# Applying the first norms' weight and offset at the eviction of the transposed tile, not inside the projection weights

## The edit

`take_xn_t` multiplies by `ln_w` and adds `ln_b` (one value for each partition, since the tile is transposed there) while it evicts the tile from PSUM, for both layers. The products of offset and weights on TensorE, their eviction, the additions to the biases and the scaling of all weights on VectorE are gone, and with them the buffers for them; the projections' biases are read from where they were loaded. The load of `consts` (with the identity) is issued before the weights of layer 0, and 17 instead of 16 warm-up matmuls stand at the start. `weights0` is now called `condition` and lacks the copy to `ln_b_wide`.

```diff
...
             return Signal(sem(name), per_batch)
-        consts = sb("consts", [P, 2 * P + B + 2])
+        consts = sb("consts", [P, 2 * P + B])
         ident = consts[:, 0:P]
         block_diag = consts[:, P:2 * P]
         sum_batches = consts[:, 2 * P:2 * P + B]
-        sum_sides = consts[:, 2 * P + B:2 * P + B + 2]
         ident_bf = sb("ident_bf", [P, P], BF16)
         w_qv0 = sb("w_qv0", [P, KT, 2 * D])
         w_k0 = sb("w_k0", [P, KT, D])
...
         pair = lambda k: cols[:, k:k + 2 * KT].rearrange("p (i f) -> p i f", f=KT)
         ln_w, ln_b, ln2_w, ln2_b = (pair(2 * KT * k) for k in range(4))
         b_emb = cols[:, 16:24].rearrange("p (i o) -> p i o", o=4)
-        bias_col_in = cols[:, 24:30].rearrange("p (i f) -> p i f", f=KT)
+        bias_col = cols[:, 24:30].rearrange("p (i f) -> p i f", f=KT)
         cond = cols[:, 30:46].rearrange("p (c b) -> p c b", b=B)
-        ln_b_wide = sb("ln_b_wide", [P, 2, KT, P])
-        bias_col = sb("bias_col", [P, 3, KT])
         vec = sb("vec", [P, 5 * D])
-        bias_qv0_in = vec[:, 0:2 * D]
-        bias_v1_in = vec[:, 2 * D:3 * D]
+        bias_qv0 = vec[:, 0:2 * D]
+        bias_v1 = vec[:, 2 * D:3 * D]
         bias_out = vec[:, 3 * D:5 * D].rearrange("p (i d) -> p i d", i=2)
-        bias_qv0 = sb("bias_qv0", [P, 2 * D])
-        bias_v1 = sb("bias_v1", [P, D])
         cond_tanh = sb("cond_tanh", [P, TE // P, B])
         cond_t = sb("cond_t", [P, TE // P, 32])
         emb = sb("emb", [P, 2, 4, B])
...
         w_emb = [v.rearrange("p (c n) -> p c n", c=TE // P) for v in (
             qk[:, :, :, :].rearrange("p f s t -> p (f s t)"),
             qk_part[:, 0:2, :, :, :].rearrange("p a f s t -> p (a f s t)").bitcast(F32))]
-        cond_part, bias_part = tanh_h, half_h[:, 0, 0:D]
+        cond_part = tanh_h
         mask1_wide = qk_rest[0:B, :, :, :].rearrange("p f s t -> p (f s) t")
         mask1_rows, mask1_rest = mask1_wide[:, 0, :], mask1_wide[:, 1:4, :]
         q_stack = sb("q_stack", [P, H1, T], BF16)
...
         loads = ("cols", "ident", "x_first", "w_k0_qv0", "vectors", "masks", "w_qkv1", "w_emb", "w_out", "x_rest")
         loaded = {name: sem(f"loaded_{name}") for name in loads}
-        s_tanh_c, s_cond_t, s_wide, s_ident_bf = sem("s_tanh_c"), sem("s_cond_t"), sem("s_wide"), sem("s_ident_bf")
-        s_bias0_ps, s_weights0, s_bias1_ps, s_setup = sem("s_bias0_ps"), sem("s_weights0"), sem("s_bias1_ps"), sem("s_setup")
+        s_tanh_c, s_cond_t = sem("s_tanh_c"), sem("s_cond_t")
+        s_ident_bf = sem("s_ident_bf")
+        s_emb_ps, s_setup = sem("s_emb_ps"), sem("s_setup")
         s_setup_pool, s_setup_dve = sem("s_setup_pool"), sem("s_setup_dve")
         s_zeros = sem("s_zeros")
-        s_bias1_read = sem("s_bias1_read")
+        s_emb_read = sem("s_emb_read")
         s_last = sem("s_last")
         s_part_ps, s_part = sem("s_part_ps"), sem("s_part")
         s_mask_parts, s_mask_kept = sem("s_mask_parts"), sem("s_mask_kept")
...
         OUT_BANKS = (4, SIDE)
-        WARM_START, WARM_NORM, WARM_PARTS, WARM_EARLY, WARM_LAST_NORM, WARM_LAST_TANH = 16, 4, 6, 5, 16, 8
+        WARM_START, WARM_NORM, WARM_PARTS, WARM_EARLY, WARM_LAST_NORM, WARM_LAST_TANH = 17, 4, 6, 5, 16, 8
...
             load("cols", cols[:, :], a["cols"])
             load("x_first", x[:, 0, :, :], a["x"][0].rearrange("(n p) d -> p n d", p=P))
+            load("ident", consts[:, :], a["consts"])
             load("w_k0_qv0", w_k0[:, :, :], rows(a["L0_cond_Wk"]))
             load("w_k0_qv0", w_qv0[:, :, 0:D], rows(a["L0_cond_Wq"]))
             load("w_k0_qv0", w_qv0[:, :, D:2 * D], rows(a["L0_cond_Wv"]))
-            load("ident", consts[:, :], a["consts"])
             load("vectors", vec[:, :], a["vectors"].rearrange("(a n) -> a n", a=1).to_broadcast([P, 5 * D]))
             load_mask(0)
             load("masks", by_batch[:, 8:16, :], a["mask_cols"])
...
             def take_xn_t(layer, b, f, bank):
                 act.wait_ge(tp_ready[2 * layer].sem, tp_ready[2 * layer].at(b, f + 1))
-                nc.scalar.copy(xn_t[layer][:, f, :], ps[:, bank, :]).then_inc(xnt_ready[layer].sem, 1)
+                nc.scalar.activation(xn_t[layer][:, f, :], ps[:, bank, :], ACT.Identity, bias=ln_b[:, layer, f:f + 1],
+                                     scale=ln_w[:, layer, f:f + 1]).then_inc(xnt_ready[layer].sem, 1)
             def modulate(layer, b, f, bank):
...
                 for i in range(2):
                     act.wait_ge(s_part_ps, i + 1)
                     nc.scalar.copy(cond_part[:, i, :], ps[:, 6 + i, :]).then_inc(s_part, 1)
-                act.wait_ge(s_part_ps, 3)
-                nc.scalar.copy(bias_part, ps[:, 5, 0:D]).then_inc(s_part, 1)
                 for j in range(2):
                     a_half(b, j)
...
             nc.vector.memset(zeros[:, :], 0.0).then_inc(s_zeros, 1)
-            def weights0():
+            def condition():
                 dve.wait_ge(loaded["cols"], 16)
-                nc.vector.tensor_copy(ln_b_wide[:, :, :, :], ln_b[:, :, :].unsqueeze(3).to_broadcast([P, 2, KT, P])
-                                      ).then_inc(s_wide, 1)
                 dve.wait_ge(s_tanh_c, 1)
                 link(nc.vector.memset(cond_t[:, :, :], 0.0))
                 now = cond_t[:, :, 0:B]
                 link(nc.vector.scalar_tensor_tensor(now, cond_tanh[:, :, :], 1.0, cond, ALU.add, ALU.mult))
                 nc.vector.tensor_scalar(now, now, 0.5, None, ALU.mult).then_inc(s_cond_t, 1)
-            def gains(layer, weights):
-
-                for f in range(KT):
-                    for wt in weights:
-                        last = nc.vector.tensor_scalar(wt[:, f, :], wt[:, f, :], ln_w[:, layer, f:f + 1], None, ALU.mult)
-                return last
-
-            def biases0():
-
-                dve.wait_ge(s_bias0_ps, 1)
-                gains(0, (w_k0, w_qv0)).then_inc(s_weights0, 1)
-                nc.vector.tensor_tensor(bias_col[:, 0, :], ps[:, 4, 0:KT], bias_col_in[:, 0, :], ALU.add)
-                dve.wait_ge(loaded["vectors"], 16)
-                link(nc.vector.tensor_tensor(bias_qv0[:, :], ps[:, 5, :], bias_qv0_in, ALU.add))
-
             def rest_of_setup():
                 dve.wait_ge(loaded["ident"], 16)
                 nc.vector.tensor_copy(ident_bf[:, :], ident).then_inc(s_ident_bf, 1)
-                dve.wait_ge(s_bias1_ps, 1)
-                nc.vector.tensor_tensor(bias_col[:, 1:3, :], ps[:, 4, 32:32 + 2 * KT].rearrange("p (i f) -> p i f", f=KT),
-                                        bias_col_in[:, 1:3, :], ALU.add)
-                nc.vector.tensor_tensor(bias_v1[:, :], ps[:, 5, D:2 * D], bias_v1_in, ALU.add)
-
+                dve.wait_ge(s_emb_ps, 1)
                 nc.vector.tensor_tensor(emb[:, :, :, :], ps[:, 4, 0:2 * 4 * B].rearrange("p (i o b) -> p i o b", i=2, o=4),
                                              b_emb[:, :, :].unsqueeze(3).to_broadcast([P, 2, 4, B]), ALU.add
-                                        ).then_inc(s_bias1_read, 1)
-                link(gains(1, (w_q1, w_k1, w_v1)))
-                dve.wait_ge(s_bias1_read, 1)
+                                        ).then_inc(s_emb_read, 1)
+                dve.wait_ge(s_emb_read, 1)
                 link(nc.vector.tensor_scalar(emb_s1[:, :, :, :], emb[:, :, 0:KT, :], 1.0, 0.5, ALU.add, ALU.mult))
                 nc.vector.tensor_tensor(film[:, :, 0, :, :], emb_s1[:, :, :, :],
                                         ln2_w[:, :, :].unsqueeze(3).to_broadcast([P, 2, KT, B]), ALU.mult)
...
                         residual(0, self.b, j, self.wide + j)
             def stage_a(b):
-                weights0()
+                condition()
                 st = StageA(b)
                 dve.wait_ge(loaded["x_first"], 16)
                 st.stats()
                 norm_apply(0, b, tokens_of(b))
-                biases0()
                 st.mask()
                 for f in range(KT):
                     if f == KT - 1:
                         dve.wait_ge(loaded["masks"], 2 * 16)
                     st.keys(f)
+                dve.wait_ge(loaded["vectors"], 16)
                 for j in range(2):
                     st.take_qv(2 * j)
                     st.take_qv(2 * j + 1)
...
             pe.wait_ge(s_zeros, 1)
             keep_warm(WARM_START, 7)
-            def bias_column(to, wt, layer):
-                for o in range(KT):
-                    for f in range(KT):
-                        last = mm(to[:, o:o + 1], wt[:, f, o * P:(o + 1) * P], ln_b[:, layer, f:f + 1],
-                                  start=(f == 0), stop=(f == KT - 1))
-                return last
-
-            def bias_row(to, wt, layer):
-                for f in range(KT):
-                    last = mm(to, ln_b_wide[:, layer, f, :], wt[:, f, :], start=(f == 0), stop=(f == KT - 1))
-                return last
-
             def rest_of_setup():
                 pe.wait_ge(qv_read.sem, 1)
...
```

(31 more changed lines are left out.)

## The computation

```python
xn = _ln(x, ln_w, ln_b)                      # (x - mean) * rstd * ln_w + ln_b
q = xn @ Wq + bq
k = xn @ Wk + bk + (1.0 - src_mask) * -1000000.0
v = (xn @ Wv + bv) * src_mask
...
# layer 0: q = softmax over the head's features, k = softmax over tokens
att = einsum('bnhd,bnhl->bhdl', k, v); y = einsum('bnhd,bhdl->bnhl', q, att)
# layer 1: att = softmax(q k^T + mask), y = att v
...
emb_out = silu(emb) @ W_emb + b_emb          # scale, shift
hh = _ln(y, ln2_w, ln2_b) * (1.0 + scale) + shift
return x + silu(hh) @ W_out + b_out
```

## Baseline

| what | before |
|---|---|
| time, median of 3 | 447.61 us (446.9 to 447.67) |
| span of the profiled execution | 445.0 us |
| TensorE busy | 401.5 us (90%) |
| VectorE busy | 330.9 us (74%) |
| ScalarE busy | 243.0 us (55%) |
| ScalarE copy of `xn_t` from PSUM (L547) | 16 times, mean 581 ns |
| load of the other batches of x | issued at 10.24 us, 13.6 us to land |
| loads of the two `w_out` | issued at 12.96 and 18.55 us, 10.3 and 6.7 us to land |
| granted TensorE clock, 8.00 to 12.30 us | 1.00 |
| the same, 12.30 to 21.70 us and 21.70 to 25.60 us | 0.72 and 0.50 |

### One profiled run, no edit

One profiled execution on the slowest core, in us unless ns is written; L12 is line 12 of the kernel. 1 busy time (PEld: TensorE's weight loads), 2 busy tenths in 40 slices (PEclk: granted clock), 3 DMA queues, 4 the chain that ended last, 5 costly groups with the idle time before them and its releaser, 6 DMA issues.

```text
span 445.0 us, 6566 instructions
## 1 busy us (share of the span) xinstructions
PE 401.5 (90%) x1971; PEld 184.4 (41%) x1971; DVE 330.9 (74%) x709; ACT 243.0 (55%) x432; POOL 89.8 (20%) x82
## 2 busy tenths in 40 slices
PE   8198998989985899999988999998999998989986
PEld 4045647474473523433522334542343542233334
DVE  4955897989746798676778877788887777888223
ACT  1014253431543116777665787666788657667742
POOL 2950313113035101043101125101024300000000
PEclk9789899999997999999998999999999999999999
DMA  8910000000056401036611026632024552000101
GB/s 244 380 66 2 0 25 0 24 1 1 1 177 178 145 24 50 2 119 192 193 46 28 1 74 184 195 100 74 1 71 135 179 162 73 1 1 1 49 0 47
DMA packets 25768, 36.08 MB, mean 81 GB/s; under 512 B 2120, under 2 KB 21000, under 8 KB 25744
## 3 DMA queue, kind: packets, MB, share of 16 engines
q1 hardware_dynamic: 25744, 35.79, 25.7%
HBM read 20.96 MB, written 14.69 MB: 80 GB/s over the span
## 4 chain that ended last, share of the span: by engine, by line
PE 62%; DVE 20%; issue 7%; ACT 6%; POOL 3%; DMA 1%; SPq 0%; DVEq 0%; ACTq 0%; POOLq 0%
PE ps L1381 12%; PE ps L1205 12%; PE ps L1365 9%; PE ps L1336 9%; DVE row_max L990 8%; PE ps L1191 4%; PE ps L1199 3%; DVE stats L802 2%; PE ps L1176 2%; PE ps L1251 2%; ACT probs L658 2%; POOL rstd L473 2%; PE ps L1395 1%; DVE xn_in L825 1%; DVE xn_mid L825 1%
## 5 line engine op out<-in xcount | busy, mean ns | idle before, releaser
L990 DVE TENSOR_REDUCE row_max<-ps 128x1 f32<-128x512 f32 x256 | 167.5, 686 | 45.0 <-PE ps L1336 44.2
L658 ACT ACTIVATE probs<-ps 128x512 f32<-128x512 f32 x256 | 142.3, 595 | 64.0 <-PE ps L1365 63.3
L1336 PE MATMUL ps<-k_stack,q_stack 99*128 99x512 bf16 x256 | 98.5, 385 | 7.5 <-DVE row_max L990 5.7
L1365 PE MATMUL ps<-q_stack,k_stack 101*128 101x512 bf16 x256 | 96.5, 383 | 5.0 <-ACT probs L658 5.0
L1381 PE MATMUL ps<-probs,v 128*32 128x512 f32 x512 | 70.9, 612 | 0.0
L1365 PEld LDWEIGHTS ps<-q_stack,k_stack 101*128 101x128 bf16 x256 | 24.5, 97 | 66.2 <-ACT probs L658 36.2
L1336 PEld LDWEIGHTS ps<-k_stack,q_stack 99*128 99x128 bf16 x256 | 25.0, 98 | 55.7 <-DVE row_max L990 38.3
L471 POOL TENSOR_TENSOR var_eps<-mean_var,eps_col 128x4 f32<-128x4 f32 x15 | 3.0, 199 | 193.3 <-DVE mean_var L809 193.3
L1205 PE MATMUL ps<-w_out,tanh_h 128*128 128x256 f32 x128 | 30.6, 380 | 0.2
L1114 PE MATMUL ps<-zeros 128*128 128x512 bf16 x87 | 27.7, 416 | 1.2 <-DVE zeros L749 1.2
L1205 PE MATMUL ps<-w_qv,xn_t 128*128 128x512 f32 x64 | 28.8, 592 | 0.0
(11 more groups left out here) (135 smaller groups left out, 519.0 us busy)
## 6 DMA issues: line engine op xcount, KB each, us to landing
scratch<-qk_part SPq DMA_DIRECT2D x16, 384.0 KB, 3.2
q_stack<-scratch SPq DMA_DIRECT2D x16, 384.0 KB
k_stack<-scratch SPq DMA_DIRECT2D x16, 384.0 KB
scratch<-qk_part SPq DMA_DIRECT2D x16, 256.0 KB, 2.5
scratch<-qk_part SPq DMA_DIRECT2D x16, 128.0 KB, 1.8
x<-in_x SPq DMA_DIRECT2D x1, 1536.0 KB, 13.6
out<-x SPq DMA_DIRECT2D x3, 512.0 KB, 3.2
mask_wide<-in_mask_BxSx_fk SPq DMA_DIRECT2D x4, 256.0 KB, 3.2
```

Source lines behind the costliest of these rows:

```text
L658: nc.scalar.activation(probs[:, s % PROBS, hh, :], ps[:, SCORES + u % 3, :], ACT.Exp).then_inc(probs_ready.sem, 1)
L990: nc.vector.tensor_reduce(row_max[:, g, n, m:m + 1], ps[:, MAXIMA + i % 2, :], AX.X, ALU.max).then_inc(a_read.sem, 1)
L1336: mm(ps[:, MAXIMA + i % 2, :], q_stack[0:K_MAX, h, n * P:(n + 1) * P], k_stack[0:K_MAX, h, :], start=True, stop=True).then_inc(a_ps.sem, 1)
L1365: mm(ps[:, SCORES + u % 3, :], k_stack[0:K_EXP, g * HG + hh, m * P:(m + 1) * P], q_stack[0:K_EXP, g * HG + hh, :], start=True, stop=True). ...
```

## On the chip

The kernel now needs 3.3% less time.

The kernel takes 431.99 us (431.04 to 433.44, 4 runs) against 447.25 us before (446.75 to 447.67, 4 runs): the ratio is 0.9666, with a 95% interval of 0.9646 to 0.9686, and the medians are 15.3 us apart. The forecast was 433.7 us in a range of 430.5 to 437.0.

A forecast was written before the change was run, and what follows sets the result against it. The kernel's start was taken as bound by VectorE's scaling of layer 0's weights. Gains of 10.4, 2.5 and 2.0 us (14.9), against costs of 0.5 and 0.5 us, led to 433.7 us, range 430.5 to 437.0.

The forecast's parts named there:

- The start of the keys: Batch 0, layer 0: without the wait for VectorE's weight scaling, key matmuls start near 11.3 us, 10.4 us earlier.
- the longer evictions: ScalarE's 16 scaled evictions each take 0.15 us more, 2.3 us mostly beside TensorE's other work; counted as 0.5 us slower.
- The clock: First batch's keys: without the wait before them TensorE should keep its full clock, giving 2.5 us more gain.
- The rest of the setup: After the keys: TensorE loses bias products and VectorE two additions ahead of the embedding, together 2.0 us less.
- contention of VectorE's work with the clears: First batch's keys: VectorE's work on them now runs beside GpSimd's clears, which may hold it; 0.5 us slower.
- The loads of x and of the output weights: Setup: these loads land by 26 us, before they are wanted near 28 us.
- The way to the other side: Layer 1: denser TensorE work gets less clock, 4% of some 370 us, ending near 448.5 us; slower had chance 0.02.

## Review

### Why the prediction was right

**The main cause.** The kernel became 15.3 us faster by the medians (14.7 in the traced executions) mainly because TensorE no longer waits some 10 us for VectorE to scale layer 0's weights. The key projection's matmuls of the first batch ("the keys") start at 11.76 us instead of 21.75. Those 10 us were hardly work: they were VectorE held behind GpSimd. The four scalings take 1.4 us when VectorE gets to them first and 11.2 us (10.52 to 21.70) when GpSimd does. With the norm's weight and offset still folded into the weights and GpSimd merely told to wait for the scaled weights, the kernel took 435.1 us against 447.1. So about 10 to 12 of the 15 us come from the end of a collision, TensorE's clock (below) included, and 3 to 5 us from the work that the change removes. The traces agree: up to the second batch's keys that one wait brings 12.4 us (52.74 to 40.37 us), and the whole change 14.4.

**What set the collision off.** The products of offset and weights did, by holding VectorE's scaling back and not by their own cost. The scaling may not touch the weights before the products have read them, and so it began at 10.52 us. GpSimd had begun its addition of the output bias at 9.83. With the scaling put back on the changed kernel, free to begin at 9.61 us, the kernel took 430.75 us; with the same scaling held until 10.57 us it took 444.18; with the products alone put back it took 433.21. The collision needs the scaling and a start later than GpSimd's. The forecast named the clears beside the scaling, but it treated the whole wait as one thing that the change removes; the experiments split it. That is no flaw in the sum, since the change removes both parts. The change also loads the identity earlier and adds one warm-up matmul; neither was measured alone. In the kernel that kept the old order of loads and only made GpSimd wait, the keys start at 11.88 us, 0.12 later.

**What the rows show of the lock.** Each late scaling ends 0.15 to 0.3 us after a GpSimd instruction, and 0.35 and 0.48 us are what the small and the large one take alone. The Trainium skill, SBUF — State Buffer, section "Who interferes with whom", says that `tensor_scalar` in a two-port mode and GpSimd exclude each other for a whole instruction and that the order of issue decides who blocks; this case's traces agree in both directions, 3.68 us for a scaling of 0.35 us when GpSimd was first, and 1.23 us for a GpSimd instruction of 0.2 us when VectorE was. Which mode an instruction runs in, no row shows.

**The start of the keys.** Forecast 10.4 us earlier, measured 9.99. The transposes did follow the norm at once, as forecast, but the norm itself ended 0.21 us later (9.75 us against 9.54). The eviction of the two tiles took 1.45 us instead of 1.07 and lies on this path, 0.38 of the 0.5 us that were counted for the longer evictions.

**The clock.** Forecast 2.5 us less for the keys, measured 2.45 (6.12 to 3.67 us). In the wait of the kernel before, TensorE's granted clock was 1.00 until 16.00 us and 0.50, the lower of its two levels, from 16.50 to 25.60. With nothing changed but 36 more warm-up matmuls in the wait, the keys took 3.70 us and the kernel 444.85 us against 447.07. So the idle wait brought the clock down there. Work right before the keys doesn't always hold it up: with the scaling put back on the changed kernel TensorE was busy from 8.86 us on, and the clock was 0.50 from 10.80 to 14.20 us, so that the keys took 4.93 us. TensorE had been idle 2.46 us before 8.86 there; in the changed kernel, with 2.32 us, the clock stayed at 1.00. What decides between the two is open, and so part of the 2.45 us is not certain to be won in a kernel that is a little different.

**The rest of the setup.** The bias products and additions of layer 1 were forecast at 2.0 us less, and contention of VectorE's work with the clears at 0.5 us more; the stretch became 1.76 us shorter. With the change made for layer 1 alone the same stretch became 2.52 us shorter, so the work removed was under-counted by half a microsecond, and the contention by a quarter (0.76 us). The two errors partly cancel, which is luck. The contention is there since VectorE now does its work on keys and values beside the clears. In the chain of waits of the kernel after (start us, us, what):

```profile
17.02 2.80 DVE mask_now L821
...
25.02 2.02 DVE probs L857 x2
27.03 1.09 DVE ident_bf L757
```

The copy of four mask values per partition takes 2.88 us, against 0.16 before, and ends with the clear of k_stack (19.82 and 19.79 us). The centring of the queries takes 1.17 and then 2.02 us, against 0.76 each time before, and the cast of the identity 1.17 against 0.22. TensorE is done with the embedding's sums at 27.23 us and VectorE reads them at 28.05, 0.8 us that the change leaves behind. With layer 1 alone changed, where GpSimd was done by then, VectorE read them 0.05 us after TensorE. The loads of x and of the output weights, which had to land before this point, did so by 25.0 us; the transposes behind it waited for the embedding, not for a load.

**The eviction elsewhere.** ScalarE is busy 3.0 us longer in it (16 times 0.19 us; 0.15 had been forecast, from the mean of another scaled eviction that overlaps its neighbour). From the start of the second batch's keys to the end the kernel is nevertheless 0.29 us shorter than before, so no cost of the other evictions shows; their price by themselves was not measured. The Trainium skill, ScalarE: Activation LUTs, section "What ACT_TABLE_LOAD costs", gives about 93 ns for each operand read from a column; by that two of them would make an estimated 186 ns, and the means differ by 190 (771 and 581).

**The way to the other side** was that TensorE, fed more densely, would be granted less clock in layer 1, 4% of some 370 us. It was not: over the last 330 us, from just before the first projection of layer 1 (115.98 us in the kernel before), the granted clock was 0.98 before and 0.99 after. These are 330 us and not 370, so that 4% would have been 13 us.

### What to carry to other kernels

When VectorE's instructions in a stretch take many times their usual length, look at GpSimd's rows beside them before counting them as work: ends that line up show who holds whom, and moving one start by a microsecond, or adding one wait, can bring most of what a rewrite brings, as it did here (10 to 12 of 15 us). What a change to a setup removes should be priced twice, by the work it takes out and by the order it changes. Long clears on GpSimd belong where VectorE's scalings, copies and casts are not on the path; cutting them into pieces short enough to be waited for may also serve, but no run here tried it.

### What the hardware did that was not expected

The two sides of the collision are not alike. When GpSimd was first, the engines took turns: one scaling, one clear, and so on, four times over. The same came back when the scaling was put back and begun late. When VectorE was first, it ran its four scalings back to back (9.61 to 11.01 us) while GpSimd's instruction, begun at 9.83, was held for all of them and ended at 11.06. Each order was seen with its own instructions (clears on one side, a one-element addition on the other), so what makes the difference is open. And the noise was larger on the chip of the experiments than in the first runs: the unchanged kernel took from 441.91 to 449.0 us there and 446.75 to 447.67 at first, which is why the gain of changing layer 1 alone had to be read from its timeline.
